# A deformable-convolution block: 44 strip steps written out in place of loops with registers

## The edit

The helper that runs the steps no longer makes a loop: it calls the step function 44 times with a plain integer, so that every wait value, slice and constant column is a constant in the instruction. GpSimd's gathers of strips 2 to 39 are written out in the same way, and its increment of `slot_taken` before each gather, made only where the strip number is a register, is gone with them. No operation on data is added, left out or moved within its engine's order.

```diff
-def run_steps(eng, step, table=None):
-
-    def loop(first, last, with_table):
-        with eng.Fori(first, last, 2) as i:
-            for par in range(2):
-                step(i + par, par, Flags(table=with_table))
-
-    def straight(first, last):
-        for i in range(first, last):
-            step(i, i % 2, Flags(i))
-
-    straight(0, 6)
-    if table is None:
-        loop(6, NS - 2, False)
-    else:
-        loop(6, table - 1, True)
-        straight(table - 1, table + 1)
-        loop(table + 1, NS - 2, False)
-    straight(NS - 2, STEPS)
+def run_steps(eng, step):
+    for i in range(STEPS):
+        step(i, i % 2, Flags(i))
@@ sync
-            run_steps(eng, step, table=(B - 1) * PARTS)
+            run_steps(eng, step)
@@ gpsimd
-                first = b * STRIPS
-                if b == 0:
-                    for c in range(2):
-                        gather(c, c, b)
-                    first = 2
-                with eng.Fori(first, (b + 1) * STRIPS, 2) as c:
-                    for par in range(2):
-                        gather(c + par, par, b)
+                for c in range(b * STRIPS, (b + 1) * STRIPS):
+                    gather(c, c % 2, b)
```

## What the kernel has to compute

```python
out_normal = _conv(x, w_normal)                                # x: (4, 128, 80, 80) f32, 3x3, pad 1
offset = concatenate([_conv(x, w_offx), _conv(x, w_offy)], 1)  # 9 + 9 channels
out_x = _deform_conv(x, offset, w_dx)     # 9 taps, bilinear at data-dependent places
out_y = _deform_conv(x, offset, w_dy)     # the same samples, other weights
out = _conv(concatenate([out_normal, out_x, out_y], 1), w_fusion)   # 384 -> 128 channels
out = relu(_bn(out, bn1...))
out = _bn(_conv(out, w_conv2), bn2...)
return relu(out + x)
```

## Where the time went without the edit

| | value |
|---|---|
| time, median of 3 | 3490.5 us (3482.33 to 3506.51) |
| the profiled execution | 3480.97 us, span 3479.1 us |
| granted TensorE clock, mean | 0.892 |
| PE busy | 2897.0 us (83%), 17840 matmuls |
| DVE busy | 1844.3 us (53%) |
| ACT busy | 1995.7 us (57%) |
| POOL busy | 1934.1 us (56%) |
| DMA, mean | 167 GB/s; gathers take 46.0% of 16 engines' span |
| chain that ended last | PE 69%, issue 14%, ACT 5%, DVE 4% |

### One profiled run, no edit

One profiled execution on the slowest core, in us unless ns is written; L12 is line 12 of the kernel. 1 busy time (PEld: TensorE's weight loads), 2 busy tenths in 40 slices (PEclk: granted clock), 3 DMA queues, 4 the chain that ended last, 5 costly groups with the idle time before them and its releaser, 6 DMA issues.

```text
span 3479.1 us, 58079 instructions
## 1 busy us (share of the span) xinstructions
PE 2897.0 (83%) x17840; PEld 2785.5 (80%) x17840; DVE 1844.3 (53%) x4940; ACT 1995.7 (57%) x4925; POOL 1934.1 (56%) x1806
## 2 busy tenths in 40 slices
PE   1468798788898889888888888888888888888899
PEld 1457688788888878888888888888878888888889
DVE  3565555555555555555555555555555555555540
ACT  3565565556665556566565556565555565655551
POOL 4666655556565555555555555555555566555530
PEclk6778889899899998999899898989998999898899
DMA  8665655555555565565656555555555555555430
GB/s 279 188 206 175 182 164 170 167 168 180 170 177 177 174 182 173 168 192 179 183 171 180 172 179 175 178 154 150 149 150 149 153 164 163 148 161 160 147 93 23
DMA packets 218690, 580.33 MB, mean 167 GB/s; under 512 B 31840, under 2 KB 87264, under 8 KB 217952
## 3 DMA queue, kind: packets, MB, share of 16 engines
q0 software_dynamic: 144000, 471.97, 46.0%
q1 hardware_dynamic: 74336, 104.06, 9.1%
HBM read 562.80 MB, written 69.73 MB: 182 GB/s over the span
## 4 chain that ended last, share of the span: by engine, by line
PE 69%; issue 14%; ACT 5%; another core or an unknown queue 5%; DVE 4%; DMA 2%; POOL 1%; ACTq 0%; DVEq 0%; SPq 0%; POOLq 0%
PE work L380 15%; PE work L382 15%; PE work L381 15%; PE turned L405 5%; PE acc L381 5%; PE acc L380 5%; PE acc L382 5%; PE work L367 3%; ACT mixed L502 2%; DVE mixed L707 2%; DMA cell_table<-in_xpix 1%; POOL cells L331 1%; DVE samp L713 1%; ACT samp L502 1%
## 5 line engine op out<-in xcount | busy, mean ns | idle before, releaser
L331 POOL DMA_INDIRECT cells<-cell_table,index x1800 | 1922.8, 1068 | 1413.6 <-DVE mixed L707 901.5
L380 PE MATMUL work<-feat,w_hi 128*128 128x320 f32 x2160 | 730.3, 338 | 97.0 <-issue 88.1
L707 DVE SCALAR_TENSOR_TENSOR mixed<-cells,wgt,mixed 128x256 f32<-128x256 f32 x1800 | 745.2, 478 | 75.0 <-issue 53.0
L502 ACT ACTIVATE mixed<-cells,wgt 128x256 f32<-128x256 f32 x1800 | 757.7, 498 | 30.1 <-DMA cells<-cell_table,index 29.3
L502 ACT ACTIVATE samp<-mixed,wgt 128x128 f32<-128x128 f32 x1800 | 618.9, 395 | 272.1 <-DVE mixed L707 267.0
L382 PE MATMUL work<-feat,w_lo 128*128 128x320 f32 x2160 | 708.9, 328 | 35.6 <-issue 35.2
L381 PE MATMUL work<-feat,w_hi 128*128 128x320 f32 x2160 | 708.6, 328 | 30.4 <-issue 30.1
L666 DVE TENSOR_TENSOR samp_lo<-turned,samp_hi 128x640 fp32r<-128x640 f32 x360 | 295.1, 820 | 647.4 <-ACT samp_hi L501 602.9
L713 DVE SCALAR_TENSOR_TENSOR samp<-mixed,wgt,samp 128x128 f32<-128x128 f32 x1800 | 512.9, 345 | 178.0 <-issue 108.3
L501 ACT ACTIVATE samp_hi<-turned 128x640 fp32r<-128x640 f32 x360 | 249.9, 694 | 621.8 <-remote 439.3
L380 PEld LDWEIGHTS work<-feat,w_hi 128*128 128x128 f32 x2160 | 436.4, 202 | 124.2 <-issue 115.6
(11 more groups left out here) (70 smaller groups left out, 3300.8 us busy)
## 6 DMA issues: line engine op xcount, KB each, us to landing
cell_table<-in_xpix SPq DMA_DIRECT2D x54, 768.0 KB
cells<-cell_table,index POOLq DMA_INDIRECT x1800
x_raw<-in_xflat SPq DMA_DIRECT2D x40, 410.0 KB
cell_table<-in_xpix SPq DMA_DIRECT2D x2, 6912.0 KB, 37.5
late<-in_x SPq DMA_DIRECT2D x40, 320.0 KB
out<-late SPq DMA_DIRECT2D x40, 320.0 KB
late<-in_weights SPq DMA_DIRECT2D x3, 1152.0 KB, 32.5
cells<-in_weights SPq DMA_DIRECT2D x1, 657.0 KB, 4.1
```

The costliest lines, as they stand in the source:

```text
L331: eng.indirect_dma_start(out=cells[:, g, :], out_offset=None, in_=table[0:(b + 1) * CELLS, :], in_offset=bass.IndirectOffsetOnAxis(ap=inde ...
L380: eng.matmul(dst, taps_hi[:, w], hi, start=start, stop=False, skip_group_check=True)
L502: return eng.activation(dst, src, ACT.Copy, scale=scale)
L707: eng.scalar_tensor_tensor(out=mixed[:, tp, j], in0=cells[:, (k * TILES + j) % GSLOTS, 2 * C:4 * C], scalar=wgt[:, par, 1, 0, j, k:k + 1], ...
```

## On the chip

Run time went up by 0.56%.

| | before | after |
|---|---|---|
| time, median of 31 runs | 3486.3 us | 3512.6 us |
| ratio, 95% interval | | 1.0056 (1.0033 to 1.0078) |
| instructions in the trace | 58,079 | 49,741 |
| TensorE slow clock (0.5), sum of stretches | 752 us in 92 | 712 us in 121 |
| TensorE idle in short gaps of 0.25 to 1.6 us | 274 us in 382 | 382 us in 528 |

The change made the kernel slower by 0.56%. The idle rows are counted from the trace, from the modelled end of one matmul to the start of the next, over the whole span. The ratio leaves out the launches over 1.5% above the fastest of their kernel (10 of 31 after, 2 of 31 before), and the profiled launch after is one of these (3536.9 us against the median of 3512.6), so its sums are read for where time lies, and the ratio for how much it is.

What follows compares the result with a forecast made beforehand. The prediction took TensorE's work, together with stretches in which all engines stand still, as the bound. Weighing gains of 72 us (3418 us) and 17 us (3473 us), it took about 38 us, for 3452 us, range 3395 to 3505.

Steps and rivals of the forecast that it cites:

- The gain from the jumps: At the loop ends of all engines: writing the steps out saves about 38 us, the likeliest case between two sums.
- one sum of 72 us: Loop ends: if written-out steps run like step 37, 16 passes give back 72 us, for 3418 us.
- the 4.5 us: Loop end: step 36, after a jump back, took 86.1 us, step 37 81.6 us; the difference was taken as the jump.
- one of 17 us: Steps 6 to 37: against written-out steps 4 and 5, a gain of only 0.55 us a step, 17 us, for 3473 us.
- That GpSimd gets cheaper but mostly waits for VectorE: GpSimd's waits and gathers: they get cheaper, but it mostly waits for VectorE, so nothing was counted.
- straight code seems to pay in small issue gaps: Written-out steps 4 and 5, 82.75 us each against 83.3: straight code loses in small gaps what the jump costs in one piece.
- That code is fetched again at each pass and that writing out fetches no more: Instruction queues, 4.30 MB moved: the loop's body seems fetched again each pass, so writing out should fetch no more than before.
- The way to slower that the prediction named: Five engines' written-out code fetched late under gathers' traffic: 32 x 2.8 = 90 us lost, 3580 us; slower by over 1%: chance 0.12.

## Looking back

### Why the prediction was wrong

The main cause of the result: the jumps' pauses were removed, and TensorE lost more than that again to short pauses that come with the gathers' traffic, and a faster GpSimd made these more frequent. The loop ends cost 3.0 us each: without gathers, writing everything out brought the time from 2745.3 to 2697.0 us. With gathers that gain did not come: with all engines but GpSimd written out the kernel took 3495.9 us, 0.9989 of before (0.9950 to 1.0028), and with GpSimd written out too 1.0056 of before. TensorE's idle time in gaps of 0.25 to 1.6 us went from 274 to 339 and 382 us in the profiled launches. Setting the same written-out gathers 0.1 us and 0.3 us further apart on average, by a small memset and a wait for it ahead of each, gave 3387.9 and 3108.6 us (0.967 and 0.888 of before).

Point by point:

- The gain from the jumps, 38 us, between one sum of 72 us (the 4.5 us by which the step after a jump was longer than the next, in each of 16 passes) and one of 17 us: this is the larger step that failed. That loop ends cost a few microseconds a pass was right: alone they cost 3.0 us, 48 us in all. But the sum of 72 us needed written-out steps to run like the looped step without a jump, and they did not: with GpSimd's loop kept, the 16 steps that had carried a jump took 83.4 us in place of 86.6, and the 16 others 83.8 us in place of 80.0. What came of the 38 us was 0.11% of the time, some 4 us, with an interval that includes zero. That is some 34 us of the 60 us between forecast and measurement.
- The 4.5 us were also read from one pair of steps. Over all 16 passes of the kernel before, the two kinds of steps differ by 6.6 us, and single steps scatter from 77 to 93 us, so one pair could not size the jump. Without gathers the two kinds differ by 2.8 us.
- That GpSimd gets cheaper but mostly waits for VectorE, so that nothing was counted for it: this step failed too. GpSimd written out costs 0.67% beside written-out engines, some 23 us of those 60, and alone, beside looped ones, it made the kernel 2.9% slower. It waits in total, but it works in rows of mostly 5 to 15 gathers; without the register instructions between them the gathers of a row start 1.290 us apart in place of 1.346, and TensorE's pauses begin sooner in a row. Before, most groups of pauses begin at the 9th gather (32 of 105); with all written out at the 8th (56 of 137); with GpSimd alone looped at the 9th and the 11th (20 each of 77). In the 7 us ahead of a fall of the clock TensorE idled 2.2 us on average, and behind it the clock is at 1.2 GHz for 5.9 us on average, in which a matmul starts every 0.27 us and not 0.15.
- That written-out steps 4 and 5 were hardly shorter than looped ones (82.75 us against 83.3) because "straight code seems to pay in small issue gaps": the observation was right, its cause was wrong. Without gathers the written-out kernel keeps TensorE busy 1000 of 1000 us. The small gaps come with the gathers, looped or not; they were in the trace before as well, 274 us of them. That this comparison forecast the smaller gain, and so came nearer to the result, is luck.
- That code is fetched again at each pass and that writing out fetches no more: right. The instruction queues moved 3.17 MB in place of 4.30.
- The range, 3395 to 3505 us, ended below the 3512.6 us measured. The way to slower that the prediction named was late fetches of written-out code under the gathers' traffic. The small stops do come with that traffic, but late fetches are not what they are: of 413 short stops of TensorE with no releaser, 16 coincide with a packet of its instruction queue, and within a group it stops again after 1 to 4 matmuls, where one packet brings some 126.

What is shown and what is not. Shown: TensorE's short gaps come with the gathers (382 us of them in the changed kernel, 13 us in the same kernel without gathers), and with the gathers 1.57 us apart in place of 1.29 they fall to 76 us, those with no releaser from 413 to one between 600 and 3300 us, and the time by 12% (0.8883 against 1.0056). The kernels without gathers also computed on zeros where samples were; the wider spacing had the real data, so the data alone is not the cause. Not shown: how the gathers act on TensorE. The pauses stand at any matmul, with DMA engines 12 of 16 busy on average against 8 otherwise, and TensorE's restarts keep a beat of 0.71 us that is not the gathers' 1.25 us. Neither the bytes, nor the descriptors that GpSimd writes, nor the load of all engines together was tried alone. The page "SBUF — State Buffer" of the Trainium skill (under "Practical consequences") states that TensorE waits on no other engine for its ports and that DMA does not contend with a compute engine; if that holds here the cause lies elsewhere than in those ports, and no run here tells. Nor is it shown why, at nearly the same pace of the gathers (1.346 and 1.359 us), the written-out engines have 65 us more of short gaps than the looped ones, or why GpSimd written out costs 2.9% beside looped engines and 0.67% beside written-out ones, at the same pace (1.294 and 1.290 us); the first keeps the jumps' own stops as well, which by the runs without gathers are worth 48 us of the 82 us between them.

### What to carry to other kernels

An engine that waits a quarter of the time can still set the kernel's time through what it sends out while it works: before making a DMA issuer faster, look at whether TensorE shows idle "issue" gaps during its rows of DMAs, and try setting them further apart first. Loop ends are worth removing where they are the only stop (3.0 us a pass here, 1.8%), but idle time that has no releaser in the profile should be tied to a cause by leaving one traffic out, before a gain is promised for it. Whether late code is that cause can be read without a run, by laying the packets of the engine's instruction queue beside its stops. And a step's length is read from all passes of a loop, not from one pair.

### What the runs showed of the hardware that was not expected

- TensorE stopped for short times, with no releaser, while indirect gathers of 262 KB each were issued every 1.25 us: in groups of 3.6 us on average, most often from the 8th gather of an unbroken row on, with 303 of 307 restarts within a group on a beat of 0.71 us. At 1.54 us between gathers they were nearly gone (79 short gaps in place of 528, and between 600 and 3300 us one with no releaser in place of 413), though the DMA engines then moved more bytes a second (187 GB/s against 164 over the span).
- Where there were such groups the granted clock was often at 1.2 GHz: 121 slow stretches after the change, 92 before, 43 at the wider spacing, and 5 written out without gathers.
- A memset of one element a partition, with a wait for it, ahead of each gather (the commonest spacing goes from 1.25 to 1.33 us) made a kernel 3.8% faster than the same without it (0.9671 / 1.0056 = 0.962 by the ratios).
